# Four adjacency layers on eight cores: another order for the opening of layer 0, and layer 1 as products of the turned adjacency

**Profiler page.** One profiled execution on the slowest core, in us unless ns is written; L12 is line 12 of the kernel. 1 busy time (PEld: TensorE's weight loads), 2 busy tenths in 40 slices (PEclk: granted clock), 3 DMA queues, 4 the chain that ended last, 5 costly groups with the idle time before them and its releaser, 6 DMA issues.

```text
span 319.1 us, 4755 instructions; the slowest of 8 cores (316.6 to 319.1 us)
## 1 busy us (share of the span) xinstructions
PE 301.4 (94%) x1652; PEld 256.9 (81%) x1652; DVE 218.8 (69%) x633; ACT 125.3 (39%) x266; POOL 88.8 (28%) x95
## 2 busy tenths in 40 slices
PE   3978989999999999999999999999999999999990
PEld 2656868888878888888878888889989898999990
DVE  2536266777686767578788334487878888789885
ACT  3343031442343454544642125544323434246443
POOL 3052402112230303974471003542111312211111
PEclk9989899999999999999999999999999999999997
DMA  7987594202400400040342100000000000000113
GB/s 197 307 286 172 123 205 129 68 16 85 128 5 2 131 1 3 0 131 0 135 132 82 51 0 0 2 0 2 1 1 2 0 2 0 0 3 31 51 58 126
DMA packets 13139, 21.29 MB, mean 67 GB/s; under 512 B 2359, under 2 KB 3127, under 8 KB 13116
## 3 DMA queue, kind: packets, MB, share of 16 engines
q1 hardware_dynamic: 13104, 20.98, 22.2%
q10 hardware_dynamic: 12, 0.01, 0.0%
HBM read 18.89 MB, written 2.10 MB: 66 GB/s over the span
## 4 chain that ended last, share of the span: by engine, by line
PE 91%; DVE 3%; DMA 2%; ACT 2%; issue 1%; POOL 0%; ACTq 0%; DVEq 0%
PE bank L421 52%; PE bank L439 10%; PE bank L658 7%; PE bank L431 7%; PE bank L411 6%; PE bank L633 3%; PE bank L681 2%; DMA hop_rows<-in_L_gnn_bk_dram 2%; PE bank L448 1%; DVE blocks L1077 1%; ACT xs L837 1%; PE bank L682 1%; DVE xs L1379 0%; DVE cols L1082 0%; POOL w_hop_q_v_qk L359 0%
## 5 line engine op out<-in xcount | busy, mean ns | idle before, releaser
L1069 DVE TENSOR_TENSOR nodes<-bank,nodes 128x512 fp32r<-128x512 f32 x48 | 33.1, 691 | 48.9 <-ACT nodes L823 48.5
L823 ACT ACTIVATE nodes<-bank 128x512 fp32r<-128x512 f32 x48 | 28.6, 598 | 86.7 <-PE bank L421 72.7
L421 PE MATMUL bank<-w_hop_q_v_qk,featT 128*128 128x320 f32 (+1 forms) x264 | 49.8, 338 | 0.0
L364 POOL TENSOR_TENSOR cols<-cols 128x1 f32<-128x1 f32 x32 | 18.4, 577 | 110.2 <-DVE cols L1089 110.2
L421 PE MATMUL bank<-w_gcn_v,featT 128*128 128x512 f32 x192 | 47.7, 397 | 0.0
L421 PE MATMUL bank<-w_hop_edge_gcn,featT 128*128 128x512 f32 (+3 forms) x264 | 45.7, 323 | 0.8 <-ACT bias_hop L823 0.8
L421 PEld LDWEIGHTS bank<-w_hop_q_v_qk,featT 128*128 128x128 f32 x264 | 41.9, 188 | 3.4
L421 PEld LDWEIGHTS bank<-w_hop_edge_gcn,featT 128*128 128x128 f32 x264 | 39.0, 190 | 6.4 <-issue 1.6
L421 PEld LDWEIGHTS bank<-w_gcn_v,featT 128*128 128x128 f32 x192 | 35.6, 188 | 8.1
L837 ACT ACTIVATE xs<-xs,cols 128x512 f32<-128x512 f32 (+1 forms) x32 | 25.3, 803 | 19.2 <-DVE cols L1094 19.2
L359 POOL TENSOR_TENSOR w_hop_q_v_qk<-raw,w_hop_q_v_qk 128x512 fp32r<-128x512 f32 x12 | 15.3, 1302 | 42.9 <-ACT w_hop_q_v_qk L823 42.9
(11 more groups left out here) (143 smaller groups left out, 498.0 us busy)
## 6 DMA issues: line engine op xcount, KB each, us to landing
raw<-in_L_gnn_Wk_dram SPq DMA_DIRECT2D x12, 256.0 KB, 7.7
raw<-in_L_gnn_W_dram SPq DMA_DIRECT2D x12, 256.0 KB, 4.3
xT_raw<-in_xT_dram SPq DMA_DIRECT2D x8, 256.0 KB, 4.8
xs<-in_x_dram SPq DMA_DIRECT2D x8, 256.0 KB, 5.5
out_dram<-xs SPq DMA_DIRECT2D x7, 256.0 KB, 2.2
raw<-in_L_gnn_Wv_dram SPq DMA_DIRECT2D x4, 256.0 KB, 9.0
raw<-in_L_gnn_Wq_w_dram SPq DMA_DIRECT2D x4, 256.0 KB, 3.5
raw<-in_L_gnn_Wk_w_dram SPq DMA_DIRECT2D x4, 256.0 KB, 3.4
```

The costliest lines, as they stand in the source:

```text
L364: nc.gpsimd.tensor_tensor(rstd[layer][p], var_eps[layer][p], minus_half, ALU.pow) \
L421: last = mm(dst, featT[:, p % IN_FLIGHT, a, c, :], w[:, b, c, cols], start=c == 0 and i == 0, stop=stop and c == C - 1 and i == 2)
L823: return nc.scalar.activation(dst, src, ACT.Copy)
L1069: ve.tensor_tensor(dst, src, high.bitcast(F32), ALU.subtract).then_inc(done, 1)
```

**Timings so far.**

| what | value |
|---|---|
| time, median of 3 runs (range) | 321.24 us (320.55 to 321.37) |
| span of the profiled execution, slowest core (all cores) | 319.1 us (316.6 to 319.1) |
| PE busy | 301.4 us (94%) |
| PE weight load, DVE, ACT, POOL busy | 256.9, 218.8, 125.3, 88.8 us |
| share of PE in the chain that ended last | 91% |
| PE busy in 0 to 40 us | 31.85 us |
| PE busy in 110 to 184 us | 74.00 us |
| granted PE clock in 0:8, 8:16, 16:24, 24:32, 32:40 us | 1.00, 1.00, 0.83, 0.93, 0.82 |
| DMA share in the same five stretches | 0.78, 0.97, 0.85, 0.74, 0.59 |

**Computes.**

```python
# x: 128 x 64 x 512, adj: 128 x 64 x 64, all float32; every layer: x = layernorm(x + layer(x, adj))
def layer0(X, A, Wv, bv, aw, ab, Wk, bk):
    Xw = X @ Wv + bv
    sj, si = Xw @ aw[:d, 0], Xw @ aw[d:, 0]
    e = leaky_relu(sj[:, None, :] + si[:, :, None] + ab[0], negative_slope=0.2)
    alpha = A * exp(e)
    transition = alpha / (sum(alpha, -1) + 1e-12)
    H, Xk = 0, X
    for k in range(3):
        H = H + Xk @ Wk[k] + bk[k]
        Xk = transition @ Xk
    return relu(H)

def layer1(x, adj, W1, b1, W2, b2, W3, b3):
    gcn = lambda x, W, b: adj @ (x @ W) + b
    return gcn(relu(gcn(relu(gcn(x, W1, b1)), W2, b2)), W3, b3)

# layer 2: weight = adj * exp(q @ k.T), rows divided by their sums, times v
# layer 3: w = sum(adj * (q @ k.T) / 8, -1), softmax over the nodes, times v
```

**Change tried.** Layer 0: the weight of hop 0 is loaded and used first, then hop 1 with the edge matrix loaded chunk by chunk beside it, then hop 2. The edge scores of pairs 0 and 1 are now two more columns of their hop 2 product, done pair by pair in two column parts. The two edge vectors are broadcast with a 128-row factor whose first row is ones, and their load has a semaphore of its own; 4 ordinary matmuls replace 8 transposes as warm-up. The transitions are turned after the mixing and put behind the next hop 1 product, and hop 1 has a third PSUM bank. Layer 1: a slot first forms (adj x) turned, with the chunks of x as stationary factor and the turned adjacency as moving factor in ordinary float32, and then the weight product; ScalarE applies relu in SBUF. The split of the adjacency, `support`, `aggregate` and the turns of layer 1 go. In layer 3 one ordinary float32 product replaces two split ones, and the split of the key goes.

```diff
-    WARM_UP = 8
+    WARM_UP = 4
...
-            load_chunk(HOP2, 0)
+            load_chunk(HOP0, 0)
             load_xT(1)
             for c in range(1, C):
-                load_chunk(HOP2, c)
-            load(HOP1)
-            load_chunk(EDGE, 0)
+                load_chunk(HOP0, c)
+            for c in range(C):
+                load_chunk(HOP1, c)
+                load_chunk(EDGE, c)
+            load(HOP2)
             load_xT(2)
-            for c in range(1, C):
-                load_chunk(EDGE, c)
-            load(HOP0)
             sp.dma_start(adj_nat[:], adj).then_inc(s["adj_loaded"], 16)
...
+                pe.wait_ge(s["aw_loaded"], 16)
+                for a in range(2):
+                    mm(aw_ps[a], first_row[:], edge_rows[:, a * D:(a + 1) * D], start=True, stop=True) \
+                        .then_inc(s["rows_mm"], 1)
...
-            def first_hop2():
...
+            def first_hop0():
+
+                for c in range(C):
+                    wait_split(pe, HOP0, c)
+                    for p in range(2):
+                        if c == 0:
+                            wait_x0T(p)
+                        rows_chunk(hop0_ps[p], p, w_hop0, c, stop=False)
+                        if c == 0 and p == 0:
+                            sum_hop_biases()
+                    if c == HALF - 1:
+                        broadcast_edge_const()
...
-            def edge_scores(p):
...
-                rows_times(s_ps, p, slot0, slice(D, D + EDGE_COLS)).then_inc(s["s_mm"], 1)
...
+            def agg(k):
+
+                q, x = slot_pair(k), hidden_rows[:, k % IN_FLIGHT, :]
+                if slot_step(k) == 0:
+                    x = xs[:, q, :]
...
+                for c in range(C):
+                    last = mm(agg_ps[k % 2][:, c * P:(c + 1) * P], x[:, c * P:(c + 1) * P], adjT[:, q, :],
+                              start=True, stop=True)
+                last.then_inc(s["agg_mm"], 1)
+
+            def gcn_step(k):
+                pe.wait_ge(s["feat_hi"], k + 1)
+                pe.wait_ge(s["feat_lo"], k + 1)
...
+                rows_times(step_ps[k % 3], k, (w_gcn1, w_gcn2, w_gcn3)[slot_step(k)]).then_inc(s["step_mm"], 1)
...
             broadcast_edge_vectors()
-            first_hop2()
-            broadcast_edge_const()
+            first_hop0()
             first_hop1()
-            sum_hop_biases()
-            hop2_part(2, 0)
...
-            both_times(hop0_ps, w_hop0, hop0_arrived, stop=False)
-            turn_trans(0)
-            edge_broadcast(1)
-            hop2_part(2, 1).then_inc(s["hop2_mm"], 1)
+            hop2_part(0, 0).then_inc(s["hop2_mm"], 1)
+            hop2_part(0, 1).then_inc(s["hop2_mm"], 1)
+            hop2_part(1, 0)
+            edge_broadcast(0)
+            hop2_part(1, 1).then_inc(s["hop2_mm"], 1)
+
+            def turned(c):
+                if c == HALF:
+                    turn_trans(0)
+                elif c == C - 1:
+                    edge_broadcast(1)
+
+            wait_x0T(2)
+            hop1(2, before_chunk=turned)
             for p in range(PAIRS - 2):
                 mix_hop1(p)
+                hop2(p + 2)
+                mix_hop0(p)
                 turn_trans(p + 1)
-                if p > 0:
-                    hop2(p + 2)
-                if p + 3 == PAIRS:
-                    turn1(0)
-                mix_hop0(p)
-                hop1(p + 2)
-                edge_broadcast(p + 2)
-                if p + 3 == PAIRS:
-                    turn1(1)
+                if p + 3 < PAIRS:
+                    wait_x0T(p + 3)
+                    hop1(p + 3, before_chunk=lambda c: edge_broadcast(p + 2) if c == C - 1 else None)
+                else:
+                    agg(0)
+                    agg(1)
+                    edge_broadcast(p + 2)
+                    mix_hop1(p + 1)
                 hop0(p + 2)
...
             for k in range(2, SLOTS):
-                support(k)
-                if slot_step(k - 2) < GCN_STEPS - 1:
-                    turn_hidden(k - 2)
-                elif turned_after(k) is not None:
-                    turn1(turned_after(k))
+                if k + 1 < SLOTS:
+                    agg(k + 1)
                 if k == SLOTS - 2:
                     turn2(0)
                     turn2(1)
-                aggregate(k - 1)
+                gcn_step(k)
                 for group in setup_after.get(k, ()):
                     setup(group)
             query(0, 0)
-            aggregate(SLOTS - 1)
...
+            def step_relu(k):
+
+                act.wait_ge(s["hidden"], hidden_count(k))
+                rows = hidden_rows[:, k % IN_FLIGHT, :]
+                nc.scalar.activation(rows, rows, ACT.Relu).then_inc(s["relu"], 1)
...
-                dst = nbr3_ps(p)
-                mm(dst, adjT[:, p, H, :], k3[:, p % 2], start=True, stop=False)
-                mm(dst[:, 0, :], adjT[:, p, L, :], k3[:, p % 2, H], start=False, stop=True).then_inc(s["nbr3_mm"], 1)
+                mm(nbr3_ps(p), adjT[:, p, :], k3[:, p % 2, :], start=True, stop=True).then_inc(s["nbr3_mm"], 1)
```

More of the change, by code:

```diff
@@ L102, in build @@
         ones = sb("ones", [P, P])
+        first_row = sb("first_row", [P, P])
         ident = sb("ident", [P, P])
@@ L260, in hidden_count, with step_done @@
             return k // GROUP_SLOTS * (GROUP_SLOTS - IN_FLIGHT) + k % GROUP_SLOTS + 1
-        def turned_after(k):
-            return slot_pair(k + 2) if k + 2 < SLOTS and slot_step(k + 2) == 0 else None
+        def step_done(k):
+            return (s["hidden"], hidden_count(k)) if slot_step(k) < GCN_STEPS - 1 else (s_sum[1], slot_pair(k) + 1)
         block = ctx.enter_context(nc.Block())
@@ L320, in _ @@
             sp.dma_start(qk3_raw[:], Wqk3T.rearrange("(c p) n -> p c n", p=P)).then_inc(s["consts_loaded"], 16)
-            for p in range(3, PAIRS):
+            load_x(4)
+            load_xT(7)
+            for p in range(5, PAIRS):
                 load_x(p)
-                if p + 2 < PAIRS:
-                    load_xT(p + 2)
             for m, before in ((GCN3, GCN1), (Q2, GCN2), (K2, GCN3), (V2, Q2), (KT2, K2)):
@@ L365, in inv_std @@
                     .then_inc(s_rstd[layer], 1)
-            for m in (HOP1, HOP0):
-                for c in range(C):
-                    low_chunk(m, c)
+            for c in range(C):
+                low_chunk(HOP1, c)
+            low_chunk(HOP2, 0)
             for p in range(PAIRS):
@@ L412, in turn, with rows_chunk, rows_times @@
                 return last
-            def rows_times(dst, p, w, cols=slice(0, D), stop=True, before_chunk=None):
+            def rows_chunk(dst, f, w, c, cols=slice(0, D), stop=True):
+                for i, (a, b) in enumerate(PASSES):
+                    last = mm(dst, featT[:, f % IN_FLIGHT, a, c, :], w[:, b, c, cols], start=c == 0 and i == 0,
+                              stop=stop and c == C - 1 and i == 2)
+                return last
+            def rows_times(dst, f, w, cols=slice(0, D), stop=True, before_chunk=None):
                 for c in range(C):
@@ L419, in rows_times @@
                         before_chunk(c)
-                    for i, (a, b) in enumerate(PASSES):
-                        last = mm(dst, featT[:, p % IN_FLIGHT, a, c, :], w[:, b, c, cols], start=c == 0 and i == 0,
-                                  stop=stop and c == C - 1 and i == 2)
-                return last
[L425 to L434, removed]
+                    last = rows_chunk(dst, f, w, c, cols, stop)
+                return last
             def mix(dst, mT, y, start=True):
@@ L443, in broadcast_edge_vectors, with sum_hop_biases @@
             def broadcast_edge_vectors():
+                pe.wait_ge(s["aw_loaded"], 16)
+                for a in range(2):
+                    mm(aw_ps[a], first_row[:], edge_rows[:, a * D:(a + 1) * D], start=True, stop=True) \
+                        .then_inc(s["rows_mm"], 1)
+            def sum_hop_biases():
                 pe.wait_ge(s["ones_ready"], 1)
[L446 to L449, removed]
+                pe.wait_ge(s["rows_loaded"], 16 * 3)
+                mm(bias_hop_ps, ones[0:3, :], hop_rows[0:3, :], start=True, stop=True).then_inc(s["rows_mm"], 1)
             def broadcast_edge_const():
@@ L461, in wait_x0T @@
                 pe.wait_ge(s["x0T_lo"], p + 1)
-            def first_hop2():
[L465 to L471, removed]
+            def first_hop0():
[9 more added lines that the diff above has]
+                        broadcast_edge_const()
             def first_hop1():
-                both_times(hop1_ps, w_hop1, lambda c: wait_split(pe, HOP1, c), stop=False)
+                for c in range(C):
+                    wait_split(pe, HOP1, c)
+                    for p in range(2):
+                        rows_chunk(hop1_ps[p], p, w_hop1, c, stop=False)
             def hop2_part(p, part):
-                if part == 0:
+                if p == 0 and part == 0:
+                    pe.wait_ge(s["edge_weights"], 1)
```

(155 more changed lines are left out.)

292 lines of the change are left out of this document (105 added, 187 removed).

**Forecast.** The prediction took TensorE to bound the kernel wherever the change acts, holding 91% of the chain. From 321.2 us it took 8.5 for the opening and 4.6 for layer 1, giving about 308 us, range 302.5 to 313.5 us.

**Effect.** Faster: a run takes 3.8% less time than it did.

The changed kernel takes 308.12 us (median; 307.64 to 310.88) where the kernel before takes 320.89 in the same series: a ratio of 0.9622, 95% interval 0.9582 to 0.9662, so about 12.1 us less by the ratio (0.0378 of 321) and 12.8 by the two medians. In the profiled executions the slowest core's span fell from 319.1 to 305.8 us.

A forecast was written before the change was run, and what follows sets the result against it.

The forecast's parts named there:

- the opening: Before the first mixing at 43.68 us: fewer products and waits let it start near 35 us, 8 to 9 us gained.
- The two edge score products: In the opening: two products of about 1.4 us each fall away, 2.8 us less.
- The two waits: In the opening: the wait from 18.17 to 20.70 us goes, 2.5 us; small waits before hop 0 are counted by half.
- half of it: In the opening: half the excess of two 24-matmul blocks over 5.58 us, and of small waits, comes back, about 3 us.
- The slot of layer 1: Layer 1: four float32 products, about 0.95 us, replace turns and mixing, 1.14 us; 0.2 us per slot, 24 times, 4.6 us.
- The rival, weight loads that are not hidden: Layer 1's adjacency product: exposed loads make a slot 5.15 us, the kernel near 341 us; slower by over 0.3%: 0.03.
- The steady loop does the same work as before: Loop after the opening, ahead of layer 1: its work is unchanged; no gain or loss was counted.
- VectorE and ScalarE should keep up: Layer 1: both engines lose a pass each per slot, so they should keep up; no time was charged.

The follow-up runs named there:

- the other order at the hand-over: Changed kernel with pair 6's second hop operand split ahead of the last transition's blocks and weight chunks, last transition turned after the first layer 1 product: 307.80 us.

**Why the prediction was right, and which of its steps missed.**

The forecast was 308 us, and 308.12 was measured. The direction and the main mechanism were right: TensorE bounds the kernel, an opening with fewer waits and an adjacency product that costs less than mixing and turning both shorten its path. That the number fits so well is luck, as errors cancel: the opening gave 3.5 us more than forecast and layer 1 gave 1.4 more, and a wait that the forecast did not have took 6.3 back on the slowest core.

- **Main cause: the opening.** The forecast had 8.5 us; it gave 11.97 us (first mixing at 31.71 us instead of 43.68). By parts, read from the chains of the two slowest cores:
  - The weight products start 2.3 us earlier (8.39 instead of 10.70; 1.5 us in the median of the cores), since the edge vectors no longer wait for the other rows. The forecast left this out.
  - The two edge score products, 2.6 us, went, where 2.8 was forecast.
  - The two waits of 2.2 and 0.8 us went. The forecast had 2.5 for the first; 0.3 of that is the product that broadcasts the edge constant, and it stayed.
  - The same seven products take 20.9 us instead of 25.4, 4.5 us less, where "half of it" was counted, about 2 us. The granted clock, 1.00 on all cores against 0.92 to 0.96 before, is behind most of that, but not all. The first 24 matmuls took 7.47 us at a granted clock of 1.00, so the forecast was wrong to count them as a sagging clock: their first ones run at about half speed all the same (4 matmuls from 10 to 12 us). About 1.1 us of the 4.5 comes from these 24.

  Only the waits were tested by themselves. Putting the one of 2.2 us back into the changed kernel costs 4.4 us (312.56 us), and 3.6 us on the typical core (median over cores and executions). Taking it alone out of the kernel before gains 2.6 us. The earlier start and the score products are read from rows.
- **The slot of layer 1.** Forecast 0.2 us less per slot, 4.6 us; it is 0.25 us, 6.0 us in all. The term mis-sized is the overhead of four float32 products with 128 columns: 0.95 us was assumed, 0.89 is the row, close to the bound of 0.86 us worked out from the 512-column product. With this part (and layer 3's) alone the kernel took 314.49 us, 6.6 us less than before. That leaves about 5.5 us of the whole for the new order of layer 0: its opening gave 12, and its own last turn, the hand-over below, took half of it back. The rival, weight loads that are not hidden at a slot of 5.15 us, did not happen.
- **A wait that the forecast missed: the hand-over.** "The steady loop does the same work as before" was the step that failed. The loop does the same work in another order. In a steady turn two products lie ahead of a pair's hop 1 mixing, and VectorE makes the next transition beside them. At the loop's end no further hop 1 product exists, so the last transition stands in VectorE's queue behind that mixing and ahead of the split of its result, with only one product to cover both. VectorE needs 3.7 us longer than that product lasts. TensorE stands 3.72 us, then runs at about half clock for 15 matmuls, 2.6 us more on the slowest core. So the stretch from the first mixing to layer 2 took 169.5 us against 169.9 before, although the slots had given 6.0 us and the removed wait behind the first mixing 1.5 us. In the kernel with the new layer 1 alone the longest wait there was 0.63 us, so the adjacency product does not make it by itself. "VectorE and ScalarE should keep up" held inside layer 1; VectorE did not keep up just ahead of it.
- **What made the queue late.** Half of the gap is a collision: two 64x64 multiplications of VectorE took 1.12 and 1.21 us beside two GpSimd subtractions, and 0.25 us each once the subtractions were moved behind the split of pair 6's operand. The kernel before has the same two slow multiplications (1.15 and 1.23 us), but TensorE waited only 0.65 us there, as other products covered them. With that move alone the gap was 1.9 us and the typical core took 301.45 us against 305.1 for the changed kernel on the same chip.

The balance in the profiled executions, slowest core against slowest core, is 12.0 us from the opening, 0.4 from the first mixing to layer 2, and 0.9 from there to the end: 13.3 us of span.

**What to carry to other kernels.**

A total that fits is no proof of its terms: check each term at a fixed landmark in both traces (here the first mixing and the first product of layer 2). When a pipelined loop is reordered, walk through its last turn by itself, as the product that hid a latency may not exist there, and put the operand that the next matmul needs ahead of statistics in an in-order queue. A TensorE wait can cost nearly twice its length, since the clock may fall behind it: here 3.7 us cost 6.3 on the slowest core, and 2.2 us cost 3.6 on the typical one.

**What the runs showed of the hardware.**

- **The clock behind a wait.** Before the change TensorE waited from 18.49 to 20.70 us, and its windows then were:

```profile
20.00:22.00 2.00, 1.30 (x4) 1.11 (x5) 0.72 (x2) 2.00 (x5) 2.00 (x3) 0.80 1.04 354
22.00:24.00 2.00, 2.00 (x6) 1.52 (x6) 1.93 (x6) 0.25 (x1) 2.00 (x2) 0.50 0.32 124
```

  That wait was followed by 0.50 on all eight cores, and the wait of 0.8 us behind it, from 29.15 us on, on five of them. The wait of 2.2 us put into the changed kernel brought the clock down on five of eight cores only; the wait of 3.7 us on seven in one execution and on all eight in another; and a wait of 1.9 us on two of eight. So the length of the wait alone does not decide it. At 0.50 the engine is at the lower of its two levels, 1.2 instead of 2.4 GHz.
- **A clock of 0.81.** In two kernels the granted clock stood at 0.81 in the opening on all eight cores, and it got there during work, not behind a wait: for 11 to 15 us with the other order at the hand-over, and for 3.5 to 15 us in the kernel before with hop 1 split ahead of the edge constant. The changed kernel has the same opening as the first of these and stood at 1.00 on all cores in both of its profiled executions, so the order of work in the opening is not what decides. The cause is open.
- **Half speed that the granted clock doesn't show.** The first weight products of the slowest core of the changed kernel run at 0.43 us each (3 in 1.28 us) with a granted clock of 1.00 in the windows; on its other cores the same three take 0.69 to 1.27 us. On single cores the slow stretch goes on (the next 9 matmuls in 4.14 us instead of 2.29), the first mixing comes 4 us later, and such a core then sets the device time: 306.5 us against about 301.5 for the others. By the Trainium skill, page "TensorE: Matmul & The Clock Gate", section "What's actually happening", the number of slow matmuls at a kernel's start varies from run to run. The rows agree in that it varies, here also between the cores of one execution.
- **VectorE beside GpSimd.** The line of the block writes has a median of 254 ns and a longest of 1245 ns. A pair of them takes 0.51 or 0.52 us with GpSimd idle, 1.40 to 1.41 us beside one GpSimd subtraction (1.29 us) and 2.35 or 2.41 us beside two. By the Trainium skill, page "SBUF — State Buffer", section "Who interferes with whom", the two engines share a pair of ports, a VectorE `tensor_scalar` can take it, and whichever comes second blocks until the first is done. The trace agrees: 1.12 and 1.21 us with GpSimd busy, 0.25 us each with GpSimd idle.
